# Attention and gated network on eight cores: PE waits only where no older wait covers it, and the first x transfers are issued ahead of GpSimd's branch

**Profile.** How to read it: one execution, slowest core, us unless ns; L and a number is a source line. 1 busy time by engine, 2 the same in 40 slices (tenths; PEclk the granted TensorE clock), 3 DMA queues, 4 the chain that set the end, 5 groups by cost and what they waited for, 6 DMA issues and landing times.

```text
span 1204.8 us, 31786 instructions; the slowest of 8 cores (1191.9 to 1204.8 us)
## 1 busy us (share of the span) xinstructions
PE 1162.6 (96%) x11948; PEld 702.5 (58%) x11948; DVE 376.6 (31%) x774; ACT 623.0 (52%) x723; POOL 88.7 (7%) x156
## 2 busy tenths in 40 slices
PE   3999999999999999999999999999999999999997
PEld 1666767766677667776666654444444445555443
DVE  0342232322323223223234566322123332222233
ACT  0028888878889888897888855311110011111100
POOL 4000000000000000000103011111110001111000
PEclk9999999999999999999999999999999999999999
DMA  8942100011000101003609675654450125554011
GB/s 107 170 80 37 20 3 2 3 37 20 2 2 2 20 2 20 3 2 72 173 7 237 131 159 94 122 83 70 78 81 36 53 70 88 88 88 71 1 52 70
DMA packets 33429, 74.05 MB, mean 61 GB/s; under 512 B 3584, under 2 KB 11776, under 8 KB 32384
## 3 DMA queue, kind: packets, MB, share of 16 engines
q0 software_dynamic: 28240, 56.11, 28.2%
q1 hardware_dynamic: 5040, 15.81, 3.6%
HBM read 112.28 MB, written 7.86 MB: 100 GB/s over the span
## 4 chain that ended last, share of the span: by engine, by line
PE 94%; issue 2%; DMA 2%; DVE 1%; ACT 1%; POOL 0%; POOLq 0%; DVEq 0%; ACTq 0%
PE bank_o L798 14%; PE ps_s L820 13%; PE ps_s L826 13%; PE ps_s L774 12%; PE ps_u L689 9%; PE ps_s L752 9%; PE ps_u L707 8%; PE ps_u L699 5%; PE ps_u L752 4%; PE ps_u L720 3%; DMA xT<-x 2%; PE ps_s L707 1%; PE ps_s L720 1%; PE ps_s L689 1%; PE bank_o L731 1%
## 5 line engine op out<-in xcount | busy, mean ns | idle before, releaser
L866 ACT ACTIVATE PT<-ps_s 128x1024 bf16<-128x1024 f32 x546 | 527.3, 1023 | 86.9 <-PE ps_s L774 79.0
L798 PEld LDWEIGHTS bank_o<-V,PT 128*128 128x128 bf16 x4368 | 185.7, 97 | 50.6 <-issue 18.7
L798 PE MATMUL bank_o<-V,PT 128*128 128x65 bf16 x4368 | 207.0, 193 | 3.1 <-ACT PT L866 1.5
L880 ACT ACTIVATE gs<-ps_s 128x512 bf16<-128x512 f32 (+1 forms) x96 | 54.8, 571 | 225.1 <-PE ps_s L820 225.0
L820 PE MATMUL ps_s<-x1T,wgb 128*128 128x512 bf16 (+1 forms) x768 | 171.2, 366 | 0.0
L826 PE MATMUL ps_s<-x1T,wub 128*128 128x512 bf16 (+1 forms) x768 | 171.2, 366 | 0.0
L774 PE MATMUL ps_s<-Q2T,K2T 64*128 64x256 bf16 (+1 forms) x2964 | 169.1, 243 | 1.4 <-ACT PT L866 1.0
L689 PE MATMUL ps_u<-xT,wk_sb 128*128 128x512 bf16 x448 | 116.3, 387 | 21.9 <-DMA xT<-x 19.7
L997 DVE TENSOR_TENSOR hT<-ps_s,gs 128x512 bf16<-128x512 f32 (+1 forms) x96 | 63.2, 658 | 232.8 <-PE ps_s L826 218.8
L774 PEld LDWEIGHTS ps_s<-Q2T,K2T 64*128 64x128 bf16 x2964 | 98.8, 94 | 41.4 <-issue 24.5
L826 PEld LDWEIGHTS ps_s<-x1T,wub 128*128 128x128 bf16 x768 | 75.1, 98 | 80.4
(11 more groups left out here) (58 smaller groups left out, 637.8 us busy)
## 6 DMA issues: line engine op xcount, KB each, us to landing
wgb<-wg POOLq DMA_DIRECT2D x48, 256.0 KB, 3.8
wub<-wu POOLq DMA_DIRECT2D x48, 256.0 KB, 4.6
xq_sb<-bo SPq DMA_DIRECT2D x15, 512.0 KB, 6.5
xq_sb<-xq POOLq DMA_DIRECT2D x15, 512.0 KB, 11.7
y<-y SPq DMA_DIRECT2D x15, 512.0 KB, 2.6
xT<-x POOLq DMA_DIRECT2D x7, 1024.0 KB, 37.2
wd_sb<-wd POOLq DMA_DIRECT2D x6, 1024.0 KB, 11.2
wk_sb<-wk POOLq DMA_DIRECT2D x8, 256.0 KB, 4.3
```

What stands on the lines that cost most here:

```text
L798: inst = pe.matmul(ps_o[:, qt, k, :], PT[:, m % NSLOT, k, c:c + 128], V2[:, (p // 2) % 2, kc, 2 * (p % 2) + k, :], start=(kc == 0 and qt = ...
L866: act.activation(PT[:, no % NSLOT], ps_s[no % 3][:], AF.Exp, scale=SCALE).then_inc(sem_exp, 1)
L880: act.activation(gs[:, no % 2, 0:n], ps_s[no % 2][:, 0, 0:n], AF.Silu, scale=1.0 / 127.0).then_inc(sem_silu, 1)
```

**Starting point.**

| what | value |
|---|---|
| time, median of 3 (lowest, highest) | 1205.96 us (1204.62, 1266.73) |
| profiled execution, its own time | 1206.39 us |
| its span, slowest core (core 5, role 1) | 1204.8 us |
| spans of cores 0, 2, 4, 6 (role 0) | 1195.8, 1195.9, 1191.9, 1192.0 us |
| spans of cores 1, 3, 5, 7 (role 1) | 1198.5, 1199.3, 1204.8, 1203.4 us |
| PE busy | 1162.6 us (96%) |
| ScalarE busy | 623.0 us (52%) |
| VectorE busy | 376.6 us (31%) |
| PE idle before matmuls of L689, for x transfers | 19.7 us |
| DMA, mean busy share over 16 engines, 100 to 200 us | 0.10 |

**Task.**

```python
# x (4, 4096, 1024) f32; 16 heads of 64; network 1024 -> 3072 -> 1024
Q, K, V = (einsum('bse,hed->bhsd', x, W) + b for W, b in ((Wq, bq), (Wk, bk), (Wv, bv)))
w = softmax(where(causal, Q @ K.T / 8, -inf))
o = (w @ V).transpose(0, 2, 1, 3).reshape(x.shape)
x = layernorm(x + o @ Wo + bo)
h = silu(x @ wg.T / 127) * (x @ wu.T / 127)
return layernorm(x + h @ wd.T / 127)
```

**Modification.** PE's program remembers the highest value of each counter that it has waited for and leaves out a wait for a value that this covers. The semaphores of weights are waited on by the first unit of a pair or group only. In `products` the wait is once per tile of four quarters instead of once per quarter, but for a tile that has a diagonal quarter behind others, which has two. The keys 0 to 1023 of x have one place for both roles (`x01`), the rest of x lies in `x2`. GpSimd loads its role first, then issues, ahead of the branch, wk, the four parts of x's first block, wv, wq and x's second block; before, only wk was ahead of it. Spans, the stretches of rows of which Q is projected at a time, are cut at key 1024, so that none lies in both places; for role 0 they go from 512, 512, 512, 512, 128 rows to 256, 512, 512, 512, 384, for role 1 they stay. The order of the transfers stays.

```diff
-            self.spans += [(q0 + r - a, min(512, b - r)) for r in range(a, b, 512)]
+            for a1, b1 in ((a, min(b, 1024)), (max(a, 1024), b)):
+                self.spans += [(q0 + r - a, min(512, b1 - r)) for r in range(a1, b1, 512)]
...
+    x01 = place('x01', 80, [128, NEC, 1024], BF16)
...
-        xT = place('xT', (34, 32)[r], [128, NEC, role.keys], BF16)
+        x2 = place('x2', (34, 32)[r], [128, NEC, role.keys - 1024], BF16)
+        def xT(ec, k, n):
+            return x01[:, ec, k:k + n] if k + n <= 1024 else x2[:, ec, k - 1024:k + n - 1024]
...
-            for i in range(4):
-                ecs = slice(2 * i, 2 * i + 2)
-                pool.dma_start(xT[:, ecs, 0:512], d['x'][0][:, ecs, :]).then_inc(sem_x0[i], 16)
-            load_v(0)
-            pool.dma_start(wq_sb[:, 0], d['wq'][0]).then_inc(sem_wq[0], 16)
-            load_x(1)
...
             def scores(m):
-                if m >= 3:
+                if m - 2 > seen_exp:
+                    seen_exp = m - 2
                     pe.wait_ge(sem_exp, m - 2)
...
             def products(h):
                 for u in plan.for_products.get(h, ()):
-                    pe.wait_ge(sem_ev, plan.done(*u))
+                    if plan.done(*u) > seen_ev:
+                        seen_ev = plan.done(*u)
+                        pe.wait_ge(sem_ev, plan.done(*u))
                 if plan.diagonal(h):
-                    pe.wait_ge(sem_mask, plan.masked[m] + 1)
-                else:
+                    if not any(plan.diagonal(k) for k in range(4 * m, h)):
+                        seen_exp = max(seen_exp, m + 1)
+                        pe.wait_ge(sem_mask, plan.masked[m] + 1)
+                elif m + 1 > seen_exp:
+                    seen_exp = m + 1
                     pe.wait_ge(sem_exp, m + 1)
...
         def _(pool):
-            pool.dma_start(wk_sb[:, 0], d['wk'][0]).then_inc(sem_wk[0], 16)
-            pool.memset(eps_sb[:], EPS).then_inc(sem_preset, 1)
             role = pool.alloc_register('role_pool')
             pool.reg_load(role, d['role'][0:1, 0:1])
+            pool.dma_start(wk_sb[:, 0], d['wk'][0]).then_inc(sem_wk[0], 16)
+            for i in range(4):
+                ecs = slice(2 * i, 2 * i + 2)
+                pool.dma_start(x01[:, ecs, 0:512], d['x'][0][:, ecs, :]).then_inc(sem_x0[i], 16)
+            pool.dma_start(wv_sb[:, 0], d['wv'][0]).then_inc(sem_wv[0], 16)
+            pool.dma_start(wq_sb[:, 0], d['wq'][0]).then_inc(sem_wq[0], 16)
+            pool.dma_start(x01[:, :, 512:1024], d['x'][1]).then_inc(sem_xin[1], 16)
+            pool.memset(eps_sb[:], EPS).then_inc(sem_preset, 1)
             with pool.If_eq(role, 0):
```

More of the change, by code:

```diff
@@ L125, in __init__ @@
         self.unit_no = {}
+        self.first_of = set()
         self.bank = []
@@ L412, in _new @@
         no = self.unit_no[unit] = len(self.units)
+        if unit[:2] not in {u[:2] for u in self.units}:
+            self.first_of.add(unit)
         self.units.append(unit)
@@ L604, in load_x @@
                 k, n = role.xblocks[b]
-                pool.dma_start(xT[:, :, k:k + n], d['x'][b][:, :, 0:n]).then_inc(sem_xin[b], 16)
+                pool.dma_start(x2[:, :, k - 1024:k + n - 1024], d['x'][b][:, :, 0:n]).then_inc(sem_xin[b], 16)
             def add_rows(qt):
@@ L675, in tensor_program @@
         def tensor_program(pe):
+            seen_exp = seen_ev = seen_o = seen_ot = 0
             def project(unit, ps, first, last):
@@ L681, in project @@
                     if first == 0:
-                        pe.wait_ge(sem_wk[a % 2], 16 * (a // 2 + 1))
+                        if unit in plan.first_of:
+                            pe.wait_ge(sem_wk[a % 2], 16 * (a // 2 + 1))
                         if a == 0 and i:
@@ L688, in project @@
                             pe.wait_ge(sem_x0[ec // 2], 16)
-                        inst = pe.matmul(ps[:, 0:n], wk_sb[:, a % 2, ec, :], xT[:, ec, k:k + n],
+                        inst = pe.matmul(ps[:, 0:n], wk_sb[:, a % 2, ec, :], xT(ec, k, n),
                                          start=(ec == 0), stop=(ec == NEC - 1))
@@ L694, in project @@
                     if first == 0:
-                        pe.wait_ge(sem_wq[a % 2], 16 * (a // 2 + 1))
+                        if unit in plan.first_of:
+                            pe.wait_ge(sem_wq[a % 2], 16 * (a // 2 + 1))
                         if a == 0 and k + n > 512:
@@ L698, in project @@
                     for ec in range(NEC * first // size, NEC * last // size):
-                        inst = pe.matmul(ps[:, 0:n], wq_sb[:, a % 2, ec, :], xT[:, ec, k:k + n],
+                        inst = pe.matmul(ps[:, 0:n], wq_sb[:, a % 2, ec, :], xT(ec, k, n),
                                          start=(ec == 0), stop=(ec == NEC - 1))
                 else:
-                    if first == 0:
+                    if first == 0 and unit in plan.first_of:
                         pe.wait_ge(sem_wv[a % 2], 16 * (a // 2 + 1))
@@ L707, in project @@
                         inst = pe.matmul(ps[:, h * 256:(h + 1) * 256],
-                                         xT[:, ec, c * 128:(c + 1) * 128],
+                                         xT(ec, c * 128, 128),
                                          wv_sb[:, a % 2, ec, :],
@@ L713, in rows_out @@
             def rows_out(unit, ps, first, last):
+                nonlocal seen_ot
                 _, qt, half = unit
-                if first == 0:
+                if unit == ('W', 0, 0):
                     pe.wait_ge(sem_wo, 16)
-                    pe.wait_ge(sem_ot, nblock * 7 + qt // 2 + 1)
+                if nblock * 7 + qt // 2 + 1 > seen_ot:
+                    seen_ot = nblock * 7 + qt // 2 + 1
+                    pe.wait_ge(sem_ot, seen_ot)
                 for hdc in range(first, last):
@@ L725, in block_out @@
             def block_out(b):
+                nonlocal seen_o
                 if b == 0:
                     pe.wait_ge(sem_const, 16 * len(consts))
-                pe.wait_ge(sem_o, b + 1)
+                if b + 1 > seen_o:
+                    seen_o = b + 1
+                    pe.wait_ge(sem_o, b + 1)
                 for i in range(block_rows(b)[2] // 128):
@@ L757, in scores @@
             def scores(m):
-                if m >= 3:
+                nonlocal seen_exp, seen_ev
+                if m - 2 > seen_exp:
+                    seen_exp = m - 2
                     pe.wait_ge(sem_exp, m - 2)
-                elif m == 2:
+                if m == 2 and plan.nfirst > seen_ev:
+                    seen_ev = plan.nfirst
                     pe.wait_ge(sem_ev, plan.nfirst)
@@ L781, in products @@
             def products(h):
+                nonlocal seen_exp, seen_ev, seen_o
                 p, b, kc, qt = plan.quarters[h]
@@ L785, in products @@
                     pe.wait_ge(sem_preset, 3)
-                if h and kc == 0 and qt == 0:
+                if kc == 0 and qt == 0 and nblock * p + b > seen_o:
+                    seen_o = nblock * p + b
                     pe.wait_ge(sem_o, nblock * p + b)
                 for u in plan.for_products.get(h, ()):
-                    pe.wait_ge(sem_ev, plan.done(*u))
+                    if plan.done(*u) > seen_ev:
+                        seen_ev = plan.done(*u)
+                        pe.wait_ge(sem_ev, plan.done(*u))
                 if plan.diagonal(h):
-                    pe.wait_ge(sem_mask, plan.masked[m] + 1)
-                else:
+                    if not any(plan.diagonal(k) for k in range(4 * m, h)):
[3 more added lines that the diff above has]
+                    seen_exp = m + 1
                     pe.wait_ge(sem_exp, m + 1)
@@ L807, in wave @@
             def wave(w):
+                nonlocal seen_ev
                 i, q, n = plan.waves[w]
@@ L814, in wave @@
                     pe.wait_ge(sem_wgu[i % 4], 32 * (i // 4 + 1))
-                if hc == 0:
-                    pe.wait_ge(sem_ev, plan.done('T', (q + n - 1) // 128))
+                if hc == 0 and plan.done('T', (q + n - 1) // 128) > seen_ev:
+                    seen_ev = plan.done('T', (q + n - 1) // 128)
+                    pe.wait_ge(sem_ev, seen_ev)
                 if w >= 2:
@@ L833, in tensor_program @@
                     unit, ps = plan.units[no], unit_banks[plan.bank[no]]
-                    if first == 0 and plan.before[no] is not None:
-                        pe.wait_ge(sem_ev, plan.before[no] + 1)
+                    if first == 0 and plan.before[no] is not None and plan.before[no] + 1 > seen_ev:
+                        seen_ev = plan.before[no] + 1
+                        pe.wait_ge(sem_ev, seen_ev)
                     if first == 0 and plan.bank[no] and no >= plan.nfirst:
```

**Predicted.** PE was taken to bound the kernel, busy for 1162.6 of 1204.8 us. From 1206.0 us, 6.5 us for the start and 1.0 us for the waits were taken off, giving 1198.5 us, between 1191 and 1205.

**After the run.** The kernel now needs 3.2% less time.

The kernel after takes 1167.04 us (median of 4 runs, 1166.34 to 1167.72), the kernel before in the same rounds 1206.45 us (median of 4): 39.4 us less, ratio 0.9678 with a 95% interval of 0.9659 to 0.9697. The other three of the kernel before have the median 1205.96 us, and nine more, taken with the experiments, 1206.48 us.

What follows compares the result with a forecast made beforehand.

Steps and rivals of the forecast that it cites:

- the start gives 6.5 us: Start of the kernel: x's second block, issued ahead of the branch, lands about 6 to 7 us earlier; 6.5 us taken.
- The stand of 6.03 us: Start: GpSimd stands still 6.03 us after loading its role, and only then issues the four parts of x's first block.
- The waits that go are worth 1 us: Attention: some 1,500 waits of one core go, for values reached long before; counted as 1 us.
- the stretch that was read: Attention: 22 matmuls of the products in 0.68 us, 31 ns each, with a wait between every two.
- The weight loads follow each other evenly.: Attention, products: weight loads are no further apart where a wait lies between them; hence 1 us rather than 13 us.
- The rival of 13 us for the waits: Attention: three quarters of 4 ns over 4368 matmuls are the waits', 13 us, giving 1187 us; no chance of its own.

**Why the prediction was wrong.**

The main cause of the 39.4 us is that PE's sequencer has fewer waits to pass in the attention. With the waits left out and nothing else changed the kernel took 1169.25 us against 1206.48 us: 37.2 us. With the earlier transfers and the new place of x alone it took 1199.57 us: 6.9 us. The sequencer spends 105 ns on a wait whose value was reached long before. Issuing each wait of the products twice put the two starts 105 ns apart, and made the kernel 164 us longer (1369.48 against 1205.42 us) for 2,184 more waits in a core of role 1. That is 75 ns for each, less than 105, since a part of them still passed while PE was busy: 827 of core 1's 1,891 distances from pair to pair stayed at 30 to 39 ns.

- **PE bounds the kernel, and the start gives 6.5 us.** Right in size. The first matmul of core 5 came 5.7 us earlier, that of the second block 5.4 us, and the part alone measured 6.9 us. Two things were not foreseen. The stand of 6.03 us was read from a core of role 1 and taken for all. Cores of role 0 had none: in the kernel before they issued their first x transfer at 3.60 to 4.11 us, those of role 1 at 8.64 to 9.87 us. So the gain is in role 1 only, with both parts a core of role 0 is the last, and the parts do not add up (44.1 us alone, 39.4 us together). And GpSimd's stand at its branch did not vanish in core 5; the first transfers are now ahead of it, and it shrank from 6.03 to 3.96 us.
- **The waits that go are worth 1 us, since they are for values reached long before.** This is the step that failed. That a wait never has to wait says nothing of the time its sequencer needs to pass it. Each of them is an instruction in PE's own stream, and there were 2,547 of them in a core of role 1, not some 1,500. Two products need 62 ns of PE, and one wait with the four instructions of two products needs 126 ns of the sequencer. Where the sequencer was ahead, the products ran 31 ns apart: in the stretch that was read, it passed the first wait 1.24 us before that wait's product, and lost some 64 ns of this lead with most pairs. Where its lead was used up, every second distance was 97 ns. That the lead is built up during the long matmuls of the projections is inferred; with waits ahead of 216 ns matmuls it stood at 3.86 us.
- **"The weight loads follow each other evenly."** That was nearly true of the stretch looked at, 22 products in 0.68 us with 29 and 33 ns between weight loads by turns, and was taken for the whole attention. Another 22 of them on the same core, 13 us later, took 1.50 us, and 0.83 us without the waits. The page of the kernel before already had the total: products held 14% of the chain, 13.5% of 1204.8 us or 163 us, which is 37 ns for each of 4368. At the 31 ns of the chosen stretch they would hold 135 us, so some 27 us were to be accounted for before the result was known. The traces' starts give 24.9 us less from product to product, 2.3 us of which are two single long gaps; a core of role 1 without such gaps has 22.2 us.
- **The rival of 13 us for the waits was bounded too low.** It took the best pace seen (31 ns) less the ideal (27 ns) as all that waits could cost, while the losses were elsewhere, in distances of 97 ns. The pace of 31 ns did not change at all when the waits went: in a core of role 1 the median distances are 29 ns inside a pair and 33 ns between pairs, before and after. The waits alone gave 37.2 us, 24 us more than this rival allowed.
- **That waits outside the products are free** was assumed by silence. With only the products' waits thinned out the kernel took 1178.44 us, so the other 965 waits of a role 1 core are worth 9 us more; 417 of them stand in the products too, the rest mostly ahead of scores, transposes and pieces of projections.
- **The cost is not one per instruction.** With 2,256 covered waits added ahead of the network's matmuls, of up to 216 ns each, the kernel took 1165.88 us, no longer than without them (1167.04 us). A wait and a matmul (about 115 ns of the sequencer by the figures above) fit into the time of a long matmul, and only short ones leave the sequencer behind.

The Trainium skill's page Perfetto Trace Analysis, section Sequencer-only Instruction, states that the profiler reports the execution of such an instruction alone, and neither its wait for the semaphore nor what follows before the next is fetched. By that page a record is a lower bound of what the sequencer spends. The traces here agree, with 51 ns in the record of each wait and 105 ns from one to the next.

Left open is why x lands later in role 0. Core 0's first matmul came at 10.87 us in the kernel before, at 9.32 us with the waits left out alone, and at 11.87 us with the new start, though it issues its first x transfer at 3.6 to 4.1 us in all three. It may be that x of eight cores now arrives at once, or that wk, issued 1.4 to 1.9 us later, holds it; no run separates that.

**What to carry to other kernels.**

Count the waits ahead of short matmuls as instructions: here each took 105 ns of PE's sequencer, so two matmuls of 31 ns with a wait ahead of them can be set by the wait; a wait that an older one covers is worth leaving out there, and worth nothing between matmuls of 200 ns. When the pace of a group is read, take its total share of the chain over its count (37 ns here) beside any single stretch (31 ns), and look for the stretches that make up the difference. Where cores have different roles, read a stand in a core of each before it is taken for the kernel: the 6.9 us of the start ended at the role that had none of it.

**What the runs showed of the hardware.**

- A wait on a reached semaphore value takes 105 ns of PE's sequencer, though its record in the trace is 51 ns long; a weight load or matmul takes it about 5 ns, worked out from the 126 ns of two of each and one wait.
- The sequencer runs ahead of the matmuls by a limited amount. In the run with waits ahead of the down projection's matmuls, a wait was passed 3.86 us before the start of its matmul in the median and never more than 3.87 us, which is 18 matmuls of 216 ns with their 18 weight loads. The Trainium skill's page TensorE: Matmul & The Clock Gate, section Architectural detail: the array is 16× 32×32, not 1× 128×128, gives 64 for the depth of this engine's queue; 36 instructions are what is seen here, and no run tells what fills the rest.
- GpSimd stood at its branch on the role in the cores that take the second side of it (role 1, `Else`), 6.03 us in core 5 before and 3.96 us after. In core 0, which takes the first side, the next DMA issue of the kernel after follows at 8.67 us, with no stand between.
- With each wait of the products doubled, the granted clock of core 1 in 100 to 500 us was 0.98 in the mean, where it was 1.00 before; PE ran 4706 matmuls in that stretch against 5939 before, with the more idle time between them:

```profile
100.00:500.00 400.00, 385.79 (x4706) 250.57 (x4706) 92.99 (x239) 269.93 (x280) 6.34 (x12) 0.98 0.06 11
```
